# Graph attention on one core: weight loads issued by another engine, and the weights' products moved into the last steps of the value loop

### Which function is being tuned?

```python
lQ, lK, lV = masked_x @ Wlq, x @ Wlk, x @ Wlv + blv
gQ, gK, gV = masked_x @ Wgq, x_bar @ Wgk, x_bar @ Wgv + bgv      # x_bar: mean row of x
es, eV = masked_x @ Wes, masked_x @ Wev + bev
local_scores = where(adj, lQ @ lK.T * scale, -1e9)
global_scores = gQ @ gK.T * scale
# softmax over local scores, global score and es, then the weighted sum of lV, gV and eV
res = le / denom @ lV + ge / denom * gV + ee / denom * eV
out = layernorm(x + maximum(res, masked_x))
```

### What was edited?

SyncE issues the ten weight and bias loads, behind the last load of x, where ScalarE issued them after the first value step. The products of the weights and those of the first tile's keys stand in value steps 12 to 15, in other banks (0 to 3), and the keys of tiles 1 and 2 in the tile loop's own first steps. In SyncE's order, pair 4 follows the first half of x's copy into the table, and pair 5 and six loads of rows follow the wait for the value stores. The value gathers also wait for the table's x. Packs 8 and 9 come one tile later, and pairs 10 and 11 are loaded one tile later. The diff is cut: the lines taken out of their old places are left out where they are the same as those put in.

```diff
             load_x(3)
+            for i, a in enumerate((Wlq, Wlk, Wgq)):
+                sp.dma_start(raw[i], half(a)).then_inc(s(f"raw{i}"), 16)
+            sp.dma_start(wgk, half(Wgk)).then_inc(s("w"), 16)
+            sp.dma_start(wgv, half(Wgv)).then_inc(s("w"), 16)
+            sp.dma_start(wevx[:, :, 3:D + 3], half(Wev)).then_inc(s("w"), 16)
...
             for t in range(3):
                 masked_in(t)
             for t in range(ROWS):
                 mask_in(t)
-            load_pair(4)
             x_in_table(0)
             x_in_table(1)
-            load_pair(5)
+            load_pair(4)
             x_in_table(2)
             x_in_table(3)
+
+            sp.wait_ge(s("v_out"), 16 * HALVES)
+            load_pair(5)
             for t in range(3):
                 own_in(t)
             for t in range(3, 6):
                 masked_in(t)
-
-            sp.wait_ge(s("v_out"), 16 * HALVES)
             load_pair(6)
             load_pair(7)
...
-                if n in (1, 2, 5, 6, 8, 9):
-                    load_pair({1: 8, 2: 9, 5: 10, 6: 11, 8: 12, 9: 13}[n])
-                if n in (14, 15):
-                    load_pair(n)
+                if n in (1, 2, 6, 7, 8, 9, 14, 15):
+                    load_pair({1: 8, 2: 9, 6: 10, 7: 11, 8: 12, 9: 13, 14: 14, 15: 15}[n])
...
             pool.wait_ge(s("idx_v"), 1)
+            pool.wait_ge(s("table_x"), 64)
             pool.wait_ge(s("v_out"), 16 * HALVES)
             gather_half(0, 1)
...
                 store_values(i)
-                if i == 0:
-                    other_weights()
-                if i == 12:
+                if i == 11:
                     act.wait_ge(s("xtc"), 2 * QUADS)
...
+                if i == 12:
+                    for j in range(3):
+                        weight_transposed(j)
+                if i == 13:
+                    act.wait_ge(s("prod"), 1)
+                    a_.mul(A[:, :, :], halves(bank[3][:, :]), -SCALE).then_inc(s("prodc"), 1)
+                if i == 14:
+                    act.wait_ge(s("prod"), 2)
+                    a_.copy(gKT[:, :], bank[0][:, 0:H]).then_inc(s("prodc"), 1)
+                    masked_transposed(0)
+                if i == 15:
+                    masked_keys(0)
...
-            PACKS = {-1: 6, 0: 7, 4: 8, 5: 9, 7: 10, 8: 11, 13: 12, 14: 13, 15: 14, 16: 15}
+            PACKS = {-1: 6, 0: 7, 5: 8, 6: 9, 7: 10, 8: 11, 13: 12, 14: 13, 15: 14, 16: 15}
...
+                if i == 12:
+                    pe.wait_ge(s("xtc"), 2 * QUADS)
+                    for j in range(3):
+                        weight_transposed(j)
+                if i == 13:
+                    pe.wait_ge(s("wTc"), 2)
+                    for d in range(H):
+                        for c in range(H):
+                            last = t_.matmul(bank[3][:, d * D:(d + 1) * D], wT[0][:, c, d * P:(d + 1) * P],
+                                             wT[1][:, c, :], start=(c == 0), stop=(c == H - 1))
+                    last.then_inc(s("prod"), 1)
...
+                if i == 15:
+                    pe.wait_ge(s("prodc"), 1)
+                    masked_keys(0)
...
-            for t in range(1, 3):
-                masked_transposed(t)
-                masked_keys(t)
-            pe.wait_ge(s("prodc"), 5 + RINGS)
...
-                if tile(n + 3) and n + 3 >= 3:
+                if tile(n + 3) and n + 3 >= 1:
                     masked_transposed(n + 3)
```

More of the change, by code:

```diff
@@ L253, in _ @@
             load_x(3)
+            for i, a in enumerate((Wlq, Wlk, Wgq)):
[3 more added lines that the diff above has]
+            sp.dma_start(wevx[:, :, 3:D + 3], half(Wev)).then_inc(s("w"), 16)
+            sp.dma_start(wes_raw[:, :].unsqueeze(2), half(Wes), allow_slow_non_contiguous=True).then_inc(s("w"), 16)
+            for i, b in enumerate((bgv, bev, blv)):
+                sp.dma_start(b_rows[i:i + 1, 0:D], b.rearrange("(a n) -> a n", a=1)).then_inc(s("w"), 16)
             for t in range(3):
@@ L375, in _ @@
             act.dma_start(wlv[:, :, :], half(Wlv)).then_inc(s("wlv"), 16)
[L377 to L385, removed]
             def transposed_x(q):
@@ L402, in weight_transposed @@
                 act.wait_ge(s("wTp"), i + 1)
-                a_.copy(wT[i], halves(bank[(4, 5, 3)[i]][:, :])).then_inc(s("wTc"), 1)
+                a_.copy(wT[i], halves(bank[i][:, :])).then_inc(s("wTc"), 1)
             def masked_transposed(t):
@@ L441, in _ @@
                                       accum_out=xbar[:, h, CONSTS:CONSTS + 1]).then_inc(s("xbar"), 1)
[L443 to L460, removed]
-            for t in range(1, 3):
-                masked_transposed(t)
-                masked_keys(t)
+                if i == 12:
[10 more added lines that the diff above has]
+                    masked_keys(0)
+                    act.wait_ge(s("prod"), 3)
+                    act.wait_ge(s("vals0"), 1)
+                    for r in range(RINGS):
+                        a_.copy(vals2[CONSTS:CONSTS + 3, r, D:2 * D], bank[1][CONSTS:CONSTS + 3, 0:D]).then_inc(s("prodc"), 1)
+                    act.wait_ge(s("prod"), 4)
+                    act.wait_ge(s("w"), 7 * 16)
+                    a_.mul(wevx[:, :, 0], bank[2][:, 0:H], -SCALE).then_inc(s("prodc"), 1)
+                    a_.mul(wevx[:, :, 1], wes_raw[:, :], -1.0).then_inc(s("prodc"), 1)
+                    a_.mul(wevx[:, :, 2], wes_raw[:, :], 0.0).then_inc(s("prodc"), 1)
             for t in range(3):
@@ L770, in weight_transposed @@
                     for c in range(H):
-                        last = t_.transpose(bank[(4, 5, 3)[i]][:, c * D + d * P:c * D + (d + 1) * P],
+                        last = t_.transpose(bank[i][:, c * D + d * P:c * D + (d + 1) * P],
                                             raw[i][:, d, c * P:(c + 1) * P], ident[:, :])
@@ L820, in _ @@
                     slots(0)
-            pe.wait_ge(s("vc"), HALVES)
[L824 to L857, removed]
-            pe.wait_ge(s("prodc"), 5 + RINGS)
+                if i == 12:
[9 more added lines that the diff above has]
+                    last.then_inc(s("prod"), 1)
@@ new lines, in _ @@
+                if i == 14:
+                    pe.wait_ge(s("wTc"), 3)
+                    pe.wait_ge(s("xbar"), 2)
+                    pe.wait_ge(s("w"), 7 * 16)
+                    for c in range(H):
+                        for h in range(H):
+                            last = t_.matmul(bank[0][:, c:c + 1], wgk[:, h, c * P:(c + 1) * P], xbar[:, h, CONSTS:CONSTS + 1],
+                                             start=(h == 0), stop=(h == H - 1))
+                    last.then_inc(s("prod"), 1)
+                    masked_transposed(0)
@@ new lines, in _ @@
+                if i == 15:
+                    pe.wait_ge(s("prodc"), 1)
+                    masked_keys(0)
+                    pe.wait_ge(s("const"), 2)
+                    for h in range(H):
+                        t_.matmul(bank[1][0:CONSTS + 3, 0:D], xbar[:, h, :], wgv[:, h, :], start=(h == 0), stop=False)
+                    t_.matmul(bank[1][0:CONSTS + 3, 0:D], pick[0:3, :], b_rows[0:3, :], start=False, stop=True).then_inc(s("prod"), 1)
+                    pe.wait_ge(s("prodc"), 2)
+                    for h in range(H):
+                        for c in range(H):
+                            last = t_.matmul(bank[2][:, h:h + 1], wT[2][:, c, h * P:(h + 1) * P], gKT[:, c:c + 1],
+                                             start=(c == 0), stop=(c == H - 1))
+                    last.then_inc(s("prod"), 1)
@@ L908, in _ @@
                         pe.wait_ge(s(f"gath{r}"), 16 * LC * (t // RINGS) + 16 * LC)
+                    if t == 0:
+                        pe.wait_ge(s("prodc"), 2 + RINGS)
                     for h in range(H):
@@ L923, in _ @@
                         pe.wait_ge(s("E"), t)
+                    else:
+                        pe.wait_ge(s("prodc"), 5 + RINGS)
                     for h in range(H):
```

### What does the profiler show before the change?

One profiled execution on the slowest core, in us unless ns is written; L12 is line 12 of the kernel. 1 busy time (PEld: TensorE's weight loads), 2 busy tenths in 40 slices (PEclk: granted clock), 3 DMA queues, 4 the chain that ended last, 5 costly groups with the idle time before them and its releaser, 6 DMA issues. The chain is left out here.

```text
span 304.2 us, 5712 instructions
## 1 busy us (share of the span) xinstructions
PE 271.3 (89%) x1628; PEld 232.4 (76%) x1628; DVE 195.4 (64%) x704; ACT 172.6 (57%) x481; POOL 161.8 (53%) x214
## 2 busy tenths in 40 slices
PE   2947999989997999799999999999999999999950
PEld 2836898768785888587788877788888888888830
DVE  0599536800999699558898678799885433444373
ACT  2505462444647654655767566666766767767631
POOL 6000000847787554768776488875665666565110
PEclk9995999996999999799999999999999999999995
DMA  7999999969269742985895348875644565544000
GB/s 248 388 397 348 357 364 389 361 215 331 79 175 325 284 142 77 309 292 145 277 312 166 110 136 245 287 216 170 185 146 140 152 177 180 167 127 134 25 18 34
DMA packets 44468, 65.65 MB, mean 216 GB/s; under 512 B 8851, under 2 KB 35222, under 8 KB 44438
## 3 DMA queue, kind: packets, MB, share of 16 engines
q1 hardware_dynamic: 31104, 38.28, 37.8%
q0 software_dynamic: 6800, 20.98, 22.9%
q10 hardware_dynamic: 6534, 6.03, 6.0%
HBM read 56.89 MB, written 12.58 MB: 228 GB/s over the span
## 5 line engine op out<-in xcount | busy, mean ns | idle before, releaser
L328 POOL DMA_INDIRECT vals<-table,idx_all x87 | 94.6, 1088 | 41.7 <-issue 28.1
L653 DVE CUSTOM_DVE_ANT_0 SE<-bank,bias 128x448 f32<-128x448 f32 x32 | 20.0, 624 | 55.7 <-PE bank L879 53.9
L900 PE MATMUL bank<-vals,PT 128*128 128x256 f32 x192 | 47.7, 385 | 0.0
L879 PE MATMUL bank<-xTl,TT 128*128 128x320 f32 x128 | 40.4, 438 | 5.0 <-ACT xTl L511 5.0
L900 PEld LDWEIGHTS bank<-vals,PT 128*128 128x128 f32 x192 | 37.4, 195 | 5.3
L503 ACT ACTIVATE o_t<-y,shift,rstd 128x256 f32<-128x256 f32 x32 | 19.2, 599 | 35.5 <-POOL shift L341 31.0
L349 POOL DMA_INDIRECT vals<-in_x,idx_all x9 | 11.0, 1221 | 49.4 <-issue 49.4
L763 PE MATMUL bank<-wlv,xT_all 128*128 128x256 f32 x128 | 31.6, 403 | 5.2 <-ACT held L395 5.2
L787 PE MATMUL bank<-mT,A 128*128 128x128 f32 x256 | 35.0, 281 | 1.1 <-ACT mT L409 1.1
L925 PE MATMUL bank<-wevx,mT 128*128 128x259 f32 x128 | 34.2, 390 | 0.0
L787 PEld LDWEIGHTS bank<-mT,A 128*128 128x128 f32 x256 | 31.9, 196 | 1.7 <-ACT mT L409 1.7
(11 more groups left out here) (136 smaller groups left out, 509.2 us busy)
## 6 DMA issues: line engine op xcount, KB each, us to landing
adj_area<-in_adj SPq DMA_DIRECT2D x14, 1024.0 KB, 8.3
m_row<-in_L_gnn_masked_x SPq DMA_DIRECT2D x32, 128.0 KB, 4.7
table<-held ACTq DMA_DIRECT2D x16, 256.0 KB
table<-in_x SPq DMA_DIRECT2D x4, 1024.0 KB, 16.6
x_own<-in_x SPq DMA_DIRECT2D x32, 128.0 KB, 3.8
out_rows<-o_t SPq DMA_DIRECT2D x32, 128.0 KB, 1.7
held<-in_x SPq DMA_DIRECT2D x2, 1024.0 KB, 10.2
vals<-in_adj SPq DMA_DIRECT2D x2, 1024.0 KB, 15.6
```

The costliest lines, as they stand in the source:

```text
L328: g_.indirect_dma_start(out=into, out_offset=None, in_=table, in_offset=bass.IndirectOffsetOnAxis(ap=idx_all[0:FILL[c], t, c:c + 1], axis= ...
L653: v_.tensor_tensor_reduce(out=Et[:, 0:KEYS], in0=bank[2][:, 0:KEYS], in1=bias[t % 3][:, 0:KEYS], scale=1.0, scalar=3.0e38, op0=ALU.add, op ...
L879: last = t_.matmul(bank[2][:, P:KEYS], TT[t % 3][:, h * P:(h + 1) * P], xTl[t % 2][:, h, :], start=(h == 0), stop=(h == H - 1))
L900: last = t_.matmul(bank[4][:, 0:D], PT[n % 2][:, c + 1, :], v, start=False, stop=(c == LC - 1))
```

### How long did it take before?

| | before |
|---|---|
| median time | 304.84 us |
| the profiled execution's own time, its span | 306.07 us, 304.2 us |
| TensorE matmul busy, granted clock | 271.3 us (89%), 0.959 |
| VectorE, ScalarE, GpSimd busy | 195.4, 172.6, 161.8 us |
| DMA moved | 65.65 MB, 216 GB/s over the span |

### Did it help?

The kernel now needs 0.84% less time.

The changed kernel takes 302.33 us (median of 20 runs, 300.46 to 303.96) where the kernel before took 304.94 us beside it (20 runs). The ratio is 0.9916, with a 95% interval of 0.9893 to 0.994: 0.84% faster (2.6 us), or 1.8 to 3.3 us.

The account below looks back on a forecast made before the run. The DMA engines were taken to set the pace until the value stores land at 65.33 us; an earlier end of that wait leaves 2.5 to 5 us at the first scores, taken as 4.3 off: 300.5 us, range 297.0 to 304.0.

Parts of the forecast that it names:

- The stores' wait: SyncE's wait for the value stores: 1.8 MB leaving the DMA queue ahead, 4.9 us, ends it near 60.5 instead of 65.33 us.
- The idle time that was to be won: TensorE's idle time and slow stretches, up to the small products behind the value loop: most of the gain, from 7 to 11 us.
- The 5.25 us for ScalarE: TensorE's standstill while ScalarE's ten weight issues hold its copies back; with slow value products after it, about 7 us.
- The chain of small products behind the loop: Behind the value loop: waits under a microsecond each, eight 128-column key products taking 2.08 us, TensorE at about half rate.
- The first scores: Start of the tiles' scores, after pair 5 lands and its pack of some 4.3 us: 71 to 73.5 us, before 75.96.
- 6 to 9 us assumed: Pair 5's landing time after the wait for the value stores: 6 to 9 us, 8.8 the median.
- that 2.5 to 5 us would be left: Gain left at the first scores, 71 to 73.5 us against 75.96; 4.3 us was taken off.
- The later packs: Packs after pair 5's, in the tile loop: may save or cost one microsecond.
- The way to a slower kernel that the prediction named: Weights in SyncE's queue keep stores until 65.3 us, first scores at 78.4, 2.5 us late: 307.3 us; slower 0.11.

### Why was the prediction right in direction, and what it mis-sized?

**The main cause.** Most of what made the kernel faster is SyncE's order: pair 4 of the adjacency rows moved behind the first half of x's copy into the table, and pair 5 and six row loads, 1.8 MB, behind the wait for the value stores. With this order alone the kernel before fell from 304.51 to 302.73 us (ratio 0.9947, interval 0.9916 to 0.9979): 1.6 of the 2.6 us that the whole change won. With it undone in the changed kernel, the time rose to 307.71 us, a ratio of 1.0109 where the changed kernel has 0.9916.

How the order acts is read from traces, one of each kernel. The last value store was seen as landed 8.3 us after its issue in the kernel before and 3.1 us after it with the order alone, and the value gathers started at 62.63 us instead of 66.14. In each of the four traces with the old order (the kernel before, the weights or the packs alone, the order undone) TensorE waits for a gather between tiles 1 and 3, for 0.32 to 5.46 us, and takes 15.5 to 20.0 us from tile 1 to tile 3. In each of the four with the new order it waits for none there, and takes 12.7 to 14.0 us. From the start of tile 8 to that of tile 31 all eight need 152.7 to 153.9 us. One trace fits badly: with the weights alone moved, the gathers also started 2.0 us sooner (64.12) and TensorE was 1.90 us ahead at tile 6, but the time did not fall; that execution was the quickest of its kernel.

**The stores' wait, and the term that was mis-sized.** The prediction took 1.8 MB at 370 GB/s, 4.9 us, off the end of that wait and put it near 60.5 us. It ended at 62.76 us: 2.57 us sooner than the 65.33 of before, not 4.9. The sum assumed that the DMA engines would go on setting the end. But the products that moved into value steps 12 to 15 hold up the last value copy (59.99 us, 56.42 before), its store is issued at 60.61, and the DMA rate has fallen to 194 and 105 GB/s by then. With the products put back behind the loop the wait ended at 60.79 us, about where the prediction had it, and the kernel took 300.94 us (ratio 0.9893), no slower than the changed one. That 1.8 MB in the queue does hold the stores back is seen with the old order put back: the wait ended at 66.03 us, 4.5 us after the last store's issue instead of 2.15.

The Trainium skill's page "DMA: Bandwidth & Descriptors", section "Issuing engines are not separate DMA queues", says that transfers issued by different engines share the same 16 DMA engines, and that issuing from several saves only the sequencers' issue time. A run here agrees: with the weight loads alone given to SyncE, ScalarE's hold-up of TensorE (5.25 us) was gone, a wait of 4.43 us for x came in its place, and the time was 303.94 us against 304.51, a ratio of 1.0004 (0.9968 to 1.0039).

**The idle time that was to be won.** The prediction looked for most of the gain in 7 to 11 us of idle and slow stretches on TensorE, and said that not all of it could be kept. Hardly any was. The 5.25 us for ScalarE became 3.93 us for the last piece of x, and the slow products behind the wait moved along with it (granted clock 0.72 from 30 to 36 us, against 0.50 from 24 to 30 us before). With the weights alone moved, the last value copy started 1.9 us sooner (54.54 against 56.42), and the time did not show even that. The chain of small products behind the loop was read as running at about half TensorE's rate; in the trace that holds for the last of its three groups of key products (2.08 us at a granted clock of 0.50), while the other two took 1.16 us each. Hiding the chain won nothing that can be seen, since one limit took the other's place: with the products behind the loop TensorE came to tile 2's rows at 80.17 us without waiting, and with them in the loop it came there at 80.15 us, after 2.34 us of waiting for a gather that started 2 us later.

**The first scores.** They were forecast for 71 to 73.5 us and came at 71.96. That was luck in part: pair 5 landed 4.97 us after its issue, sooner than the 6 to 9 us assumed, which made good most of what the stores' wait had lost against the sum. And the step from there to the gain, that 2.5 to 5 us would be left, was read at the wrong gate. A lead of 4.0 us at the first scores is 1.45 us at tile 1, because TensorE then stands still 2.34 us for the gather of tile 2, and the gathers had won only 2.46 us. With the order alone the first scores came at 76.54 us, later than the 75.96 of before, and the kernel was still 1.6 us faster.

**The later packs.** That they "may save or cost one" holds, as far as the runs can tell: packs 8 and 9 one tile later take the wait in tile 6 from 1.91 to 0.52 us wherever they are made, but the packs alone gave 303.48 us against 303.93, a ratio of 0.9984 (0.9952 to 1.0016), which can't be told from nothing. In the traces the win seems to be given back in later tiles: from the start of tile 6 to that of tile 31 the changed kernel takes 167.77 us, and with the packs put back 167.59 us.

**The whole.** The 4.3 us forecast came out as 2.6 us, at 302.33 us inside the range of 297 to 304. The term that was mis-sized is the stores' wait, 2.57 us instead of 4.9, since the last copy came later. How much of the missing 1.7 us that term explains is not shown: with the products put back the wait ended about where it was forecast, and the gain was 3.3 us by the ratio, with an interval that takes in 2.6. The way to a slower kernel that the prediction named, weights in SyncE's queue that keep the stores late, was not met: even with the 1.8 MB still ahead of the wait, the weights in that queue let SyncE past it by 64.25 us, against 65.33 before. The 307.71 us with the old order put back are near the 307.3 named for that way, but they came by another one: the first scores were early (70.48 us), and TensorE waited 5.46 us for tile 3's gather.

**What stays open.** Single executions of one kernel differ by about 1%, so parts of half a microsecond, and leads read from one trace, are uncertain. Where the 1 us beyond the order alone comes from is not shown, as neither the weights nor the packs alone gave a change clear of the noise. The products' move is known only not to have won much: 300.94 us without it and 302.33 with it, with ratios whose intervals overlap (0.9845 to 0.9941 and 0.9893 to 0.994). The moves of pair 4 and of pair 5 were not tried apart.

### What carries over to other kernels?

When a stage ends on a transfer's landing, ask what stands ahead of it in the DMA queue that nobody needs yet, and move that behind the wait; here that, with pair 4 moved too, was worth 1.6 us, while hiding a whole chain of products on TensorE won nothing that could be seen. But work that is hidden in the stage's last steps can delay the very copy whose store ends the stage: look for the new last event before taking the whole transfer time off. And count the lead at the slowest of the chains of work that start behind the wait (here the gathers), not at the first that gets away.

### What did the runs show that was not expected?

- A transfer that came early went with a slower kernel. With pair 5 loaded ahead of the wait in the changed kernel, the first scores came at 70.48 us, the earliest of all eight kernels, and the kernel was the slowest, 307.71 us. The early epilogue released a 1 MB load at 83.59 us, during the gather of tile 3, and TensorE then waited 5.46 us for that gather; from tile 1 to tile 2 it took 13.62 us (83.18 to 96.80) where the changed kernel takes 6.33 (82.64 to 88.97). After that wait the granted clock was 0.59 from 92.71 to 96.80 us. Whether the load slowed the gather was not tried by itself.
- The same wait can be followed by a slow stretch in one execution and not in another. After a wait of 1.91 us in tile 6 the granted clock was 0.66 over 4.97 us in the trace of the kernel before, and 1.00 in that of the changed kernel with the packs put back, after the same wait; tile 6 took 10.19 us (121.50 to 131.69) and 8.51 us (119.48 to 127.99).
